# Hop 3 by turns of tiles, one more chunk turned by blocks, and hop 4's visits one step closer

**Profiler page.** How to read it: one execution, slowest core, us unless ns; L and a number is a source line. 1 busy time by engine, 2 the same in 40 slices (tenths; PEclk the granted TensorE clock), 3 DMA queues, 4 the chain that set the end, 5 groups by cost and what they waited for, 6 DMA issues and landing times.

```text
span 251.7 us, 3740 instructions
## 1 busy us (share of the span) xinstructions
PE 244.9 (97%) x1136; PEld 203.0 (81%) x1136; DVE 203.2 (81%) x395; ACT 192.8 (77%) x335; POOL 16.0 (6%) x23
## 2 busy tenths in 40 slices
PE   8999999999999999999999999999999999999991
PEld 8688888888888888886888888888888888888871
DVE  0998889896789889897888979767676767798865
ACT  2999899886868787978878787777777777779850
POOL 1000000000003021130000000000000000011322
PEclk9999999999999999999999999999999999999999
DMA  6999999930000000000043210000000000301002
GB/s 219 384 390 383 386 386 387 392 133 0 0 3 3 0 0 3 0 0 1 19 105 48 59 25 3 0 0 1 4 0 0 0 0 3 83 1 42 21 24 83
DMA packets 20276, 22.59 MB, mean 90 GB/s; under 512 B 9760, under 2 KB 10656, under 8 KB 20128
## 3 DMA queue, kind: packets, MB, share of 16 engines
q1 hardware_dynamic: 19968, 22.03, 25.5%
q10 hardware_dynamic: 288, 0.33, 0.4%
HBM read 20.25 MB, written 2.10 MB: 89 GB/s over the span
## 4 chain that ended last, share of the span: by engine, by line
PE 84%; DVE 5%; ACT 3%; issue 3%; DMA 2%; SPq 1%; POOL 1%; POOLq 0%; DVEq 0%; ACTq 0%
PE filters L436 18%; PE filters L429 18%; PE filters L430 18%; PE pair L429 9%; PE pair L436 9%; PE pair L430 9%; PE weighted L404 3%; ACT ring_high L572 3%; DVE ring_low L697 2%; DMA adj<-a_t 2%; PE turned L406 1%; DVE stats L613 1%; SPq L293 1%; ACT nodes L533 1%; DVE operand_low L653 0%
## 5 line engine op out<-in xcount | busy, mean ns | idle before, releaser
L697 DVE TENSOR_TENSOR ring_low<-adj,ring_high 128x512 fp32r<-128x512 f32 x240 | 160.1, 687 | 31.4 <-ACT ring_high L572 28.7
L572 ACT ACTIVATE ring_high<-adj 128x512 fp32r<-128x512 f32 x240 | 148.7, 629 | 30.0 <-PE filters L430 14.2
L429 PE MATMUL filters<-ring_high,operand_low 128*128 128x512 f32 x156 | 61.8, 396 | 0.0
L436 PE MATMUL filters<-ring_low,operand_high 128*128 128x512 f32 x156 | 61.0, 391 | 0.2 <-DVE ring_low L697 0.2
L430 PE MATMUL filters<-ring_high,operand_high 128*128 128x512 f32 x156 | 60.8, 389 | 0.0
L436 PEld LDWEIGHTS filters<-ring_low,operand_high 128*128 128x128 f32 x156 | 29.3, 188 | 7.1 <-DVE ring_low L697 0.9
L430 PEld LDWEIGHTS filters<-ring_high,operand_high 128*128 128x128 f32 x156 | 29.3, 188 | 5.7
L429 PEld LDWEIGHTS filters<-ring_high,operand_low 128*128 128x128 f32 x156 | 29.3, 188 | 5.6
L429 PE MATMUL pair<-ring_high,operand_low 128*128 128x512 f32 x84 | 33.3, 396 | 0.0
L436 PE MATMUL pair<-ring_low,operand_high 128*128 128x512 f32 x84 | 32.9, 392 | 0.2 <-DVE ring_low L697 0.2
L430 PE MATMUL pair<-ring_high,operand_high 128*128 128x512 f32 x84 | 32.7, 390 | 0.0
(11 more groups left out here) (86 smaller groups left out, 207.0 us busy)
## 6 DMA issues: line engine op xcount, KB each, us to landing
adj<-a_t SPq DMA_DIRECT2D x48, 256.0 KB, 9.6
resident_raw<-a_t SPq DMA_DIRECT2D x16, 256.0 KB, 9.7
nodes<-x_rows SPq DMA_DIRECT2D x1, 1024.0 KB, 11.8
scratch<-turned_blocks SPq DMA_DIRECT2D x4, 256.0 KB, 2.0
turned_rows<-scratch SPq DMA_DIRECT2D x16, 64.0 KB, 2.5
lead<-lead_in SPq DMA_DIRECT2D x3, 256.0 KB, 4.0
out_rows<-nodes SPq DMA_DIRECT2D x3, 256.0 KB, 2.4
lead<-lead_in ACTq DMA_DIRECT2D x1, 192.0 KB, 2.9
```

The source lines that it names most:

```text
L429: nc.tensor.matmul(bank, y_low, a_high, start=first, stop=False)
L436: used = nc.tensor.matmul(bank, y_high, a_low, start=False, stop=last)
L572: nc.scalar.activation(ring_high[:, n % RING, :], source, ACT.Copy).then_inc(high_ready, 1)
L697: nc.vector.tensor_tensor(ring_low[:, n % RING, :], source, ring_high[:, n % RING, :].bitcast(F32), ALU.subtract).then_inc(low_ready, 1)
```

**Old kernel.**

| what | value |
|---|---|
| time, median of 3 runs | 254.26 us (253.55 to 254.32) |
| profiled execution | 253.49 us, span 251.7 us |
| granted TensorE clock | 0.998 |
| TensorE busy | 244.9 us, 97% |
| VectorE busy | 203.2 us, 81% |
| ScalarE busy | 192.8 us, 77% |
| chain that ended last | TensorE 84%, VectorE 5%, ScalarE 3%, issue 3% |

**Task.**

```python
h = relu(adj @ (x @ W1) + b1)
h = relu(adj @ (h @ W2) + b2)
x = layernorm(x + h)
f1 = adj @ x @ V1                 # V1, V2, V3: the second layer's W1, W2, W3
f2 = (adj @ adj) @ x @ V2
f3 = (adj @ adj @ adj) @ x @ V3
x = layernorm(x + (f1 + f2 + f3) / 3)
```

**Change tried.** Chunks 0 and 1 of hop 3 take their tiles by turns: tiles 0 to 11 of both, then tiles 12 to 15 of both. Chunk 3 of hop 2 joins `BY_BLOCKS`, so it is turned by VectorE's block turn and a store and four loads instead of four TensorE transposes, and its operand is split 17 steps after its sums instead of 4. The post of chunk 1 of hop 3 comes after 6 steps instead of 4, and the wide item of chunk 0 of hop 3 after 4 tiles instead of 5, with its evacuation no later than that item. In hop 4 the visits of chunk 0 come after 14 steps instead of 15, and those of chunk 1 after 9 instead of 10.

```diff
@@ -44,8 +44,8 @@
 
 BLOCK = 32
 STRIPS = P // BLOCK
-BY_BLOCKS = {(2, 0): 17, (2, 1): 18, (2, 2): 16, (4, 0): 15}
-POSTS_AFTER = {(4, 1): 10, (4, 2): 5, **BY_BLOCKS}
+BY_BLOCKS = {(2, 0): 17, (2, 1): 18, (2, 2): 16, (2, 3): 17, (4, 0): 14}
+POSTS_AFTER = {(3, 1): 6, (4, 1): 9, **BY_BLOCKS}
 
 
 def streamed(k):
@@ -56,9 +56,10 @@
 
 ALL = range(TILES)
 TURNS = {2: [(0, range(0, 8)), (1, range(0, 8)), (0, range(8, 12)), (1, range(8, 12)), (0, range(12, 16)),
-             (1, range(12, 16)), (2, ALL), (3, ALL)]}
-
-WIDE_AFTER = {(2, 0): 9, (2, 1): 11}
+             (1, range(12, 16)), (2, ALL), (3, ALL)],
+         3: [(0, range(0, 12)), (1, range(0, 12)), (0, range(12, 16)), (1, range(12, 16)), (2, ALL), (3, ALL)]}
+
+WIDE_AFTER = {(2, 0): 9, (2, 1): 11, (3, 0): 4}
 
 
 def tile_order(hop):
@@ -111,9 +112,15 @@
 LIFT_STEP = (1, 2, 0)
 
 
+def evacuation_item(hop, c):
+
+    item = BEFORE[end_of(hop, c)] + RING
+    return min(item, BEFORE[STEPS.index((hop, c, WIDE))]) if hop in LIFTS else item
+
+
 def evacuations(n):
     return [(hop, c) for hop in range(HOPS) for c in range(CHUNKS)
-            if (hop, c) != (HOPS - 1, CHUNKS - 1) and BEFORE[end_of(hop, c)] + RING == n]
+            if (hop, c) != (HOPS - 1, CHUNKS - 1) and evacuation_item(hop, c) == n]
 
 
 def norm_plan(hop, c):
@@ -326,6 +333,8 @@
             load_rows(2, 1)
             store_blocks(2, 2)
             load_rows(2, 2)
+            store_blocks(2, 3)
+            load_rows(2, 3)
             store_blocks(4, 0)
             load_rows(4, 0)
             for c in range(CHUNKS - 1):
```

**Estimate beforehand.** TensorE was taken to bound the kernel where the change acts; 254.26 us less 0.44 us of transposes gave 253.8 us, with a few tenths more possible from ScalarE. Forecast 253.7 us, between 252.9 and 254.5.

**After the run.** Change in run time: -0.37%.

The kernel before takes 254.02 us (median of 15 runs, 253.30 to 254.32), the changed one 252.85 us (15 runs, 252.44 to 253.45). The ratio is 0.9963, with a 95% interval from 0.9955 to 0.9971: faster by 0.94 us (0.74 to 1.14), which is a little over 0.3%. The two medians lie further apart, 1.17 us; this text goes by the ratio, which agrees with the means of the runs (0.94 us apart). The base differs from the 254.26 us ahead of the prediction, as that was the median of three runs.

A forecast was written before the change was run, and what follows sets the result against it.

The forecast's parts named there:

- TensorE is fed without a gap in hop 3, so four transposes less are 0.44 us less.: Hop 3: TensorE runs steps of 0.68 us without pause, so removing chunk 3 of hop 2's four transposes saves 0.44 us.
- The new order of the tiles removes no stall.: Hop 3: TensorE has no stall for the reordered tiles to remove; only a step taken off TensorE can count.
- The round trip through memory fits, as tiles 12 to 15 are wanted later.: Chunk 3 of hop 2: VectorE's 0.70 us turn and 2.0 + 2.5 us through memory fit within 11.6 us; no wait.
- The bank change of chunk 0 of hop 3 is tight but fits.: Hop 3: emptying and splitting the bank takes about 2 us, within the 2.7 us before the wide item.
- The stall that was named as the strongest way to a slower kernel: Hop 3's crowded bank change stalls TensorE about 1.5 us, giving 255.3 us; slower was given 0.11.
- The end hangs on chunk 2's normalisation, which is not moved.: Hop 4's end: ScalarE's last apply at 244.41 holds the final evacuation until 244.89; the change does not move this.
- A few tenths more: Near the end: a freer ScalarE could gain a few tenths of a us beyond the summed saving.

**Why the prediction had the direction and half of the size.**

The changed kernel is 0.94 us (0.74 to 1.14) faster. The cause is two savings of nearly equal size, which add because both lie on the path that sets the end: 0.44 us of transposes less on TensorE, and a last evacuation that begins 0.35 us sooner behind TensorE's last tile, as chunk 2 of hop 4 is normalised one step earlier. With the transposes alone put back the kernel is only 0.33 us faster than before, with chunk 2's old place alone put back only 0.36 us. The prediction had the first saving and denied the second.

It forecast 253.7 us, between 252.9 and 254.5, from a kernel before of 254.26 us: 0.56 us less, of which 0.44 us were worked out. Measured were 252.85 us, 0.05 us below the lower end of that range, but against 254.02 us for the kernel before; the gain of 0.94 us taken from 254.26 us gives 253.3 us, inside it. The result is the gain of over 0.3% to which it gave a chance of 0.32, and not the change within 0.3% to which it gave 0.57. The 0.44 us alone lie outside the measured interval; the other part came from a step that it held to be unmoved, so that the gain came out larger is not to its credit.

- *TensorE is fed without a gap in hop 3, so four transposes less are 0.44 us less.* Right. From the post of chunk 1 of hop 0 to the last post of hop 3 the changed kernel takes 165.57 us against 166.05. With the transposes put back and the rest of the change kept, the gain falls from 0.94 to 0.33 us. With them made four times over, the stretch of TensorE from that post in hop 0 to its first work after its last tile grows by 1.33 us, three times 0.44, and the time goes to 0.69 us above the kernel before.
- *The new order of the tiles removes no stall.* Right: with the new order but the transposes kept, the same stretch of TensorE is 209.20 us against 209.28.
- *The round trip through memory fits, as tiles 12 to 15 are wanted later.* Right, with 2.7 us to spare (the operand is split by 163.04 and wanted at 165.79). And the turns are what makes it fit: with the block turn but the old order of hop 3 the kernel took 5.8 us more than before, mostly from a wait of TensorE of 3.75 us and 2.56 us lost at half the clock behind it.
- *The bank change of chunk 0 of hop 3 is tight but fits.* Right: the wide item is split by 170.59, and TensorE comes to it at 172.04. The room is 1.45 us, twice the 0.7 us that four tiles less ScalarE's and VectorE's 2 us would leave, because chunk 0's weight products (0.89 us) come before the wide item on TensorE. The stall that was named as the strongest way to a slower kernel did not occur.
- *The end hangs on chunk 2's normalisation, which is not moved.* The first half was right, the second is the step that failed. The diff drops the entry of five steps for chunk 2 of hop 4, and the default is four. The reading of the trace beside it was sound: ScalarE's applies of that chunk (the writing of its normalised rows) did hold the last evacuation until 244.89, while TensorE had gone on at 244.24. Moved one step, they are over at 243.98, and the evacuation follows TensorE by 0.20 instead of 0.55 us. With this one number put back to five steps the evacuation is again 0.59 us behind, and the gain falls from 0.94 to 0.36 us; with eight steps it is 1.20 us behind, and the whole gain is gone.
- *"A few tenths more" from a freer ScalarE near the end.* Near in size, but no reason was given for it, and it was kept as a chance beside the sum. With 0.55 - 0.20 = 0.35 us as a term of its own, the sum would have been 0.44 + 0.35 = 0.79 us, inside the measured interval of 0.74 to 1.14.

What stays less sure: the kernel before with nothing moved but hop 4's visits took 0.20 us less, with an interval from 0.48 less to 0.10 more, which does not exclude zero; that their share is 0.35 us is read from the traces and from the kernels with chunk 2's visit moved back and further out. The traces are one execution of each kernel, but they agree: TensorE's stretch is 209.20 to 209.29 us in the three kernels that keep one set of the transposes, and 208.79 to 208.80 us in the three that drop them and have the new order. The sizes 0.44 and 0.35 us are from the traces too: the gain fell by 0.61 us with the transposes put back and by 0.58 us with chunk 2's visit put back, more than the traces say, but the intervals, a few tenths wide, do not tell these apart.

**What to carry to other kernels.**

Where one engine is fed without a gap, as TensorE in hop 3 here, a step moved off it can gain its full time, provided the slower way round has room; find that room by asking which tile wants the result first, and reorder the tiles to make it wide before taking the longer way. Read every entry of a schedule's table on both sides of a diff, the removed ones too: an entry that vanishes is a move to the default. At the end of a kernel, look at what stands before the last evacuation in its engine's own queue; here the normalisation of the chunk before, though short, delayed everything behind it.

**What the runs showed of the hardware that was not expected.**

With the block turn but the old order of hop 3, a wait of TensorE of 3.75 us in the midst of dense matmuls cost 2.56 us more after it was over: the granted clock fell from 1.00 to 0.50, and four tiles took 5.28 us where four at the full clock take 2.72. That is one traced execution, of 260.14 us. Of this kernel's four, two took 258.65 and 258.79 us at a mean granted clock of 0.988 and 0.987, two 260.14 and 260.6 us at 0.983 and 0.982, so the price need not be the same each time.

Moving the visit of chunk 2 of hop 4 by four steps, from 4 to 8, put its transposes four tiles later on TensorE: they start 8.6 us before TensorE's first work after its last tile with 4 steps, 5.9 us with 8. Yet the last evacuation was delayed by 1.00 us and not by 2.7: from the transposes to the last applies are 7.8 us with 4 steps, 6.3 us with 8. When the visits lie past the last items of the ring, they no longer go at TensorE's pace but as fast as their own chain of VectorE, GpSimd and ScalarE lets them; that this is the reason was read from the order of the work and not tried by itself.
